# Layer 0's chunk pipeline with two of eight products on VectorE, and new orders ahead of and behind it

## The chip, the cores and the metric

One core of a Trainium2 chip runs the whole program. The metric is the device time of one execution in microseconds, the median of several runs. The profile is of one such execution; its times are counted from the start of its span. Engine names in its rows: PE is TensorE's matmuls and PEld its weight loads, DVE is VectorE, ACT is ScalarE, POOL is GpSimd, SP is SyncE, which issues the DMAs; a "q" behind a name is that engine's instruction queue.

## The reference

Two layers, each a gated state-space mixer on a context and then a gated feed-forward. Layer 0's feed-forward is a mixture of 8 experts, of which two are chosen for all tokens by the sum of the router's logits; layer 1's has a Walsh-Hadamard transform on its hidden values, which the kernel folds into W2.

```python
x = x + tanh(g_xattn[0]) * xattn0(ctx, layernorm(x))
x = x + tanh(g_ffn[0])   * moe0(layernorm(x))
x = x + tanh(g_xattn[1]) * xattn1(ctx, layernorm(x))
x = x + tanh(g_ffn[1])   * ffn1(layernorm(x))

def xattn(ctx, z):                       # 4 batches, 512 steps, 512 channels, 16 states
    u = silu(causal_conv4(in_proj_w @ ctx) + conv_b)
    dt_lo, B, C = split(x_proj_w @ u)
    delta = softplus(dt_proj_w @ dt_lo + dt_proj_b)
    state = state * exp(delta * A) + (delta * u) * B      # step by step
    y = sum_n(state * C) + D * u
    return y * silu(z)

def moe0(x):
    logits = x @ gate_w.T
    sel = top_2(logits.sum(over tokens))
    return sum_k softmax(logits[:, sel])_k * (gelu(x @ w1[sel_k] + b1) @ w2[sel_k] + b2)
```

## The kernel before

Each engine has one instruction stream written out by hand, with waits on semaphores. It goes through phases, closed by a barrier of all engines (`end_phase`, line 253).

Phase 1 is layer 0's mixer (4 batches, b), with the preparation of layer 1's mixer (u, delta, B and C, stored to memory), the normalised tokens for the experts, the router's logits and the Hadamard transform of W2 as side work. The channels are four tiles of 128 (a unit u is a batch and a tile), the 16 states go in eight chunks of two: 128 chunks m (STEPS), of which each is 1024 wide. For chunk m ScalarE makes exp(delta * A) (`exp_chunk`, line 1024, three buffers); TensorE makes q * B (q is delta * u) as matmuls of the turned q with diagonals of B (`bx`, line 644, PSUM banks 0 to 3, two chunks); VectorE scans (`scan0`, line 1343, four state buffers); GpSimd multiplies with C (`times_c`, line 1674); TensorE adds the turned product into the unit's bank 4 or 5 (`sum_states`, line 659). GpSimd also builds B's diagonals for each batch (`diag`, line 1664).

TensorE's order in a step m is: product of chunk m + 1, sum of chunk m - 3, and then `beside(b, s)`, which names by the step s = 0 to 31 of a batch the other work that follows. The other engines have a `beside` of their own behind their part of the chunk. This order is fixed by hand; an instruction that waits holds up all behind it on its engine. The side work's PSUM banks 6 and 7 are handed out in turn by `spare` (line 560): each use waits until the use two before is released. `j` counts preparations: j = 2b is layer 0's of batch b, 2b + 1 layer 1's. The preparation runs `in_proj`, `tap0` (ScalarE) and `taps` (VectorE, three per tile, line 1276), `silu_u`, `x_proj`, `copy_xd`, `dt_proj`, then the softplus as `soft_in` and `soft_out` (lines 932 and 948) with `chain_a`, `chain_b` and `chain_q` on VectorE (lines 1288 to 1303), then `turn_q` and `copy_q`. The Hadamard steps are a load, a matmul (line 633), a copy (16 bit halves from step 16 on) and a store.

The prologue does this preparation for j = 0 in one go (lines 729 to 739 on TensorE, 1117 to 1130 on ScalarE, 1414 to 1429 on VectorE). All engines first wait for `dma_par`, six small loads. SyncE issues all loads and stores in one queue (lines 374 to 475).

Behind the last chunk stand the last batch's normalisation, transposes, 16 bit split and logits (lines 748 to 754, 1135 to 1144, 1434 to 1448), the choice of experts, the router's softmax and the barrier. Phase 2 runs the experts on TensorE (`mm3`, line 758) with layer 1's scans on the other engines, there with q * B on VectorE (`b_times`, line 1496). Its first steps need the tokens (`xT`, line 485), the first expert's w1 in halves (`split_hi`, line 1175, and `lo_weights`, line 1515) and, ahead of the first GELU in ScalarE's queue, w2's upper half.

## Time and profile before

| what | us |
|---|---|
| median of 3 runs | 2058.33 (2058.17 to 2059.66) |
| the profiled execution | 2059.11 |
| its span | 2057.3 |
| layer 0's first scan starts | 57.66 |
| layer 0's last scan ends | 663.81 |
| first expert matmul | 712.36 |

Busy over the whole span: TensorE 1879.9 us (91%), VectorE 1446.2 (70%), ScalarE 1056.2 (51%), GpSimd 852.0 (41%). Busy shares are means over stages with different limits, so the stages have to be looked at one by one. In the rows, "xN" is a count, "idle before" the engine's idle time ahead of the instruction and what ended it, and a line number is that of the instruction in the kernel before.

### The profile page before, as it was taken

How to read it: one execution, taken by the hardware profiler on the slowest of the kernel's cores; microseconds unless marked ns; L12 is line 12 of the kernel's file. 1: busy time of each engine (PE TensorE's matmuls, PEld its weight loads, DVE VectorE, ACT ScalarE, POOL GpSimd, SP SyncE). 2: the span in 40 equal slices, each digit the busy share in tenths (PEclk: the TensorE clock that was granted, in tenths of full speed). 3: DMA queues.
4: the chain of work that ended last, by engine and by line, in shares of the span. 5: the costliest groups of instructions: out<-in, count | busy, mean ns of one | idle time of the engine just before them, and what ended most of it. 6: DMA issues, size and time to landing. Idle time of an engine off the chain costs nothing. (4 is left out here: it accounts for less than half of the span.)

```text
span 2057.3 us, 26522 instructions
## 1 busy us (share of the span) xinstructions
PE 1879.9 (91%) x10322; PEld 1131.5 (55%) x10322; DVE 1446.2 (70%) x1385; ACT 1056.2 (51%) x1428; POOL 852.0 (41%) x398
## 2 busy tenths in 40 slices
PE   3998998898989389999999999999929999999999
PEld 1777777776878245555555555555524444444444
DVE  3677776776776389999999999999974444523333
ACT  3776785776675355555555555555433232321222
POOL 1679579568668044555555555555500000000000
PEclk8999998998999599999999999999969999999999
DMA  5113314313312541152217112511022121031111
GB/s 165 66 45 123 110 35 133 124 45 95 104 43 73 196 182 57 57 194 93 78 56 277 57 59 82 219 57 57 26 87 82 62 82 42 19 103 62 61 61 41
DMA packets 92576, 185.69 MB, mean 90 GB/s; under 512 B 10994, under 2 KB 27634, under 8 KB 88370
## 3 DMA queue, kind: packets, MB, share of 16 engines
q1 hardware_dynamic: 92466, 184.20, 25.6%
q8 instruction: 72, 1.18, 0.2%
q14 instruction: 38, 0.31, 0.0%
HBM read 152.32 MB, written 31.85 MB: 90 GB/s over the span
## 5 line engine op out<-in xcount | busy, mean ns | idle before, releaser
L761 PE MATMUL ps<-pool 128*128 128x512 f16 x3840 | 856.5, 381 | 25.2 <-DMA pool<-xT 19.7
L761 PEld LDWEIGHTS ps<-pool 128*128 128x128 f16 x3840 | 377.0, 98 | 453.6 <-issue 27.4
L1753 POOL TENSOR_TENSOR sc<-sc,bc 128x1024 f32<-128x1024 f32 x128 | 301.9, 2358 | 378.0 <-DVE pool L1531 255.3
L1679 POOL TENSOR_TENSOR sc<-sc,bc 128x1024 f32<-128x1024 f32 x128 | 316.1, 2474 | 173.1 <-DVE sc L1349 172.7
L1349 DVE TENSOR_TENSOR_SCAN sc<-sc,ps 128x1024 f32<-128x1024 f32 x128 | 291.5, 2280 | 83.6 <-PE ps L676 73.7
L656 PEld LDWEIGHTS ps<-bc,x_sb 128*128 128x128 f32 x2048 | 260.0, 203 | 65.8 <-issue 47.7
L1513 DVE TENSOR_TENSOR_SCAN sc<-sc,ps 128x1024 f32<-128x1024 f32 x128 | 292.1, 2282 | 4.7 <-issue 0.4
L656 PE MATMUL ps<-bc,x_sb 128*128 128x128 f32 x2048 | 271.5, 289 | 10.3 <-DVE sc L1349 9.1
L1160 ACT ACTIVATE sc<-pt,negA 128x511 f32<-128x511 f32 x256 | 163.7, 710 | 168.4 <-DVE sc L1513 151.0
L1032 ACT ACTIVATE sc<-x_sb,negA 128x511 f32<-128x511 f32 x256 | 169.9, 713 | 82.6 <-DVE sc L1349 82.2
L1506 DVE TENSOR_TENSOR ps<-pt,bc 128x1024 f32<-128x1024 f32 x128 | 184.5, 1441 | 18.0 <-DMA bc<-bc 14.3
L1250 ACT ACTIVATE bc<-ps 128x512 f32<-128x512 f32 x64 | 38.2, 597 | 275.2 <-PE ps L761 275.1
L761 PE MATMUL ps<-bc,pool 128*128 128x512 f16 x768 | 176.2, 379 | 1.8 <-DVEq L255 1.8
L761 PE MATMUL ps<-bc 128*128 128x512 f16 x768 | 176.2, 379 | 0.0
L1634 DVE SCALAR_TENSOR_TENSOR pool<-ps,bc 128x512 f32<-128x512 f32 x64 | 44.2, 691 | 186.7 <-ACT bc L1250 186.7
L1168 ACT ACTIVATE pool<-ps,b1s 128x512 f32<-128x512 f32 x128 | 87.8, 686 | 158.9 <-PE ps L761 135.0
L676 PE MATMUL ps<-ident,sc 128*128 128x128 f32 x1024 | 134.8, 276 | 0.0
L761 PEld LDWEIGHTS ps<-bc 128*128 128x128 f16 x768 | 75.1, 98 | 90.6
L761 PEld LDWEIGHTS ps<-bc,pool 128*128 128x128 f16 x768 | 75.0, 98 | 90.0 <-issue 2.2
L676 PEld LDWEIGHTS ps<-ident,sc 128*128 128x128 f32 x1024 | 118.8, 143 | 0.5 <-issue 0.5
L782 PE MATMUL ps<-ident,sc 128*128 128x128 f32 x832 | 111.8, 273 | 1.8 <-POOL sc L1753 1.6
L782 PEld LDWEIGHTS ps<-ident,sc 128*128 128x128 f32 x832 | 98.2, 140 | 23.6 <-POOL sc L1753 1.9
(144 smaller groups left out, 1971.2 us busy)
## 6 DMA issues: line engine op xcount, KB each, us to landing
pool<-in_w SPq DMA_DIRECT2D x33, 1024.0 KB, 5.4
bc<-bc SPq DMA_DIRECT2D x32, 1024.0 KB, 9.7
bc<-bc SPq DMA_DIRECT2D x32, 512.0 KB, 4.4
pool<-in_W1T SPq DMA_DIRECT2D x9, 1024.0 KB, 7.5
bc<-in_W3T SPq DMA_DIRECT2D x9, 1024.0 KB, 9.6
pt<-prep SPq DMA_DIRECT2D x16, 512.0 KB, 6.3
pool<-w2h SPq DMA_DIRECT2D x16, 512.0 KB, 4.8
pool<-in_inw SPq DMA_DIRECT2D x8, 512.0 KB, 3.7
```

The source lines that it names most:

```text
L656: last = mm(bank[2 * (m % 2) + n][:, k * P:k * P + P], qT[:, u % ET, k, :], diagB[:, NS * c + n, k, :], start=True, stop=True)
L676: last = mm(bk[:, k * P:k * P + P], h0[:, m % NH, n, k * P:k * P + P], ident[:, :], is_transpose=True, start=False, stop=True, skip_group_ ...
L761: ins = mm(out, wt[a], tok[b], start=(first and m == 0), stop=(last_k and m == 2))
L782: last = mm(bk[:, t * P:t * P + P], h1[:, m % NH1, n, t * P:t * P + P], ident[:, :], is_transpose=True, start=False, stop=True, skip_group ...
L1032: last = A(dA0[:, m % ND, n, 1:], delta0[:, et, 1:], ACT.Exp, scale=negA[0][:, et, NS * c + n:NS * c + n + 1])
L1160: last = A(dA1[:, m % ND1, n, 1:], pt[:, u % 2, 1, 1:], ACT.Exp, scale=negA[1][:, u % ET, NS * c + n:NS * c + n + 1])
L1168: A(h32[:, f % 2], bank[f % 2][:, :], ACT.Gelu_apprx_tanh, bias=b1s[:, k * FT + f:k * FT + f + 1], scale=1 / (S_X * S_W)).then_inc(h_full, 1)
L1349: V.tensor_tensor_scan(flat(h0[:, m % NH]), flat(dA0[:, m % ND]), ps[:, o:o + 2 * L], 0.0, ALU.mult, ALU.add).then_inc(scan_done, 1)
L1506: V.tensor_tensor(bx1, pt[:, u % 2, 2:3, :].to_broadcast([P, NS, L]), bc[:, 0, NS * c:NS * c + NS, :], ALU.mult).then_inc(bx1_done, 1)
L1513: V.tensor_tensor_scan(flat(h1[:, m % NH1]), flat(dA1[:, m % ND1]), flat(bx1), 0.0, ALU.mult, ALU.add).then_inc(scan1_done, 1)
L1679: G.tensor_tensor(h0[:, m % NH, :, :], h0[:, m % NH, :, :], cb0[:, NS * c:NS * c + NS, :], ALU.mult).then_inc(c_done, 1)
L1753: ins = G.tensor_tensor(h, h, bc[:, 1, NS * c:NS * c + NS, :], ALU.mult)
```

## The change

In chunks 2 and 5 of each unit (BY_V) the product q * B is made by VectorE: B's rows of these chunks are loaded to all partitions as C's are (`load_b`), GpSimd multiplies u and delta into q in place in u's buffer (`make_q0`, after D * u has been added by `d_times_u`, now a step of its own), and VectorE multiplies (`b_times0`) into the PSUM banks that the matmuls used. `times_c` of the chunk ahead waits for that product. Diagonals of these chunks are no longer built.

Each engine gets a second list, `before(b, s)`, ahead of its part of the step (on TensorE between product and sum, on ScalarE ahead of the exponentials), and all lists and SyncE's queue are written anew. The softplus chain is rounded in another order: ScalarE writes 1 + e into `lv` ahead of the logarithm, and VectorE has four steps as before.

In the prologue the parameters have a semaphore of their own, TensorE starts on context and in_proj weights, in_proj takes four banks, SiLU and x_proj go tile by tile, and the Tanh of the gates comes later. Behind the last chunk the four tiles are normalised, turned and their logits made in turn with buffers and banks of their own, and the low halves of the tokens follow the choice of experts. The first loads of phase 2 (both units' delta and u, the first B and C, both halves of `xT`) are issued ahead of the choice; w1's split comes behind two chunks of exponentials, w2's behind the third GELU.

The diff, cut:

```diff
+    BY_V = (2, 5)
+    BY_PE = tuple(c for c in range(NCH) if c not in BY_V)
+    n_v = lambda m: len(BY_V) * (m // NCH) + sum(c <= m % NCH for c in BY_V)
+    n_pe = lambda m: len(BY_PE) * (m // NCH) + sum(c <= m % NCH for c in BY_PE)
+    q0 = lambda u: ring[:, (2 * (u // ET)) % 3, u % ET, :]
...
+        def load_b(b, c):
+
+
+            if b:
+                sp.wait_ge(bd_done, n_v(NCH * (ET * b - 1) + c))
+            if c == BY_V[0]:
+                sp.wait_ge(c_out, 16 * b + 16)
+            src = d["bc0"][b:b + 1, NS * c:NS * c + NS, :].rearrange("o n t -> o (n t)")
+            sp.dma_start(flat(bb0[:, NS * c:NS * c + NS, :]), src.to_broadcast([P, NS * L])).then_inc(b_in[c], 16)
...
-            sp.dma_start(par[l][:, :, :], d[f"par{l}"].rearrange("p (e n) -> p e n", e=ET)).then_inc(dma_par, 16)
+            sp.dma_start(par[l][:, :, :], d[f"par{l}"].rearrange("p (e n) -> p e n", e=ET)).then_inc(par_in, 16)
...
         for c in range(NCH):
             load_c(0, c)
+            if c in BY_V:
+                load_b(0, c)
...
+            next_had(8 * b)
+            if more:
+                load_inw(j0)
             load_dtw(j1)
-            next_had(8 * b)
+            next_had(8 * b + 1)
...
+                load_b(b + 1, 2)
+                load_c(b + 1, 0)
...
+            store_u1(b)
+            if more:
+                load_c(b + 1, 3)
+                load_c(b + 1, 4)
+                load_inw(j0 + 1)
+                load_c(b + 1, 5)
+                load_c(b + 1, 6)
+                load_c(b + 1, 7)
...
-        store_xT(NB - 1)
+
+        sp.wait_ge(d1_out, 32 * NB)
+        for n in range(2):
+            sp.dma_start(pt[:, n, 0:2], d["prep1"][0, 0:2, n].rearrange("a p t -> p a t")).then_inc(pt_in1[n], 16)
+        sp.wait_ge(u1_out, 16 * NB)
+        sp.wait_ge(xT_out, 32 * HB)
+        sp.dma_start(xT[0], d["xT"][0, 0].rearrange("(k p) t -> p k t", p=P)).then_inc(xT_in, 16)
+        sp.wait_ge(bc1_out, 16)
+        LAST0 = NCH * (NB * ET - 1)
+        sp.wait_ge(c_done, LAST0 + 2)
+        sp.wait_ge(bx_done, n_pe(LAST0 + 1))
+        sp.wait_ge(bd_done, n_v(LAST0 + 1))
+        for a in range(2):
+            src = d["bc1"][0:1, DS * a:DS * a + CH, :].rearrange("o n t -> o (n t)")
+            sp.dma_start(flat(bc[:, a, 0:CH, :]), src.to_broadcast([P, CH * L])).then_inc(bc_in[0], 16)
+        sp.wait_ge(bd_done, n_v(STEPS - 1))
+        sp.dma_start(xT[1], d["xT"][0, 1].rearrange("(k p) t -> p k t", p=P)).then_inc(xT_in, 16)
         sp.wait_ge(sel_ready, 1)
         sp.dma_start(d["sel"], topi[0:1, :]).then_inc(sel_out, 16)
         sp.wait_ge(sel_out, 16)
         up_weights(sp.value_load(d["sel"][0:1, 0:1], min_val=0, max_val=E - 1), 0, 0)
+        store_xT(NB - 1)
...
+            if hf:
+                sp.wait_ge(up_done, 64 * hf + CR_UP)
+            for a in range(2 if hf else 0):
+                sp.dma_start(xT[a], d["xT"][hf, a].rearrange("(k p) t -> p k t", p=P)).then_inc(xT_in, 16)
...
         def in_proj(j, et):
-            bk = spare(("in", j, et), conv_done, ET * j + et + 1)
+            if j:
+                bk = spare(("in", j, et), conv_done, ET * j + et + 1)
+            else:
+                bk = use_bank[("in", 0, et)] = bank[et]
...
 
             u, c = m // NCH, m % NCH
-            if c == 0:
+            if c in BY_V:
+                return
+            if c == BY_PE[0]:
                 pe.wait_ge(qT_ready, u + 1)
             if u % ET == 0:
-                pe.wait_ge(diag_done, NCH * (u // ET) + c + 1)
...
+        def d_times_u(u):
...
             b, et = u // ET, u % ET
             bk = bank[4 + u % 2]
...
+            if u == 0:
+                pe.wait_ge(diag0_ready, 1)
+            if u >= 2:
+                pe.wait_ge(gated, u - 1)
+            if et == 0:
+                pe.wait_ge(u_done, 2 * b + 1)
+            for k in range(TT):
+                last = mm(bk[:, k * P:k * P + P], ring[:, (2 * b) % 3, et, k * P:k * P + P], diagD0[:, et, :],
+                          start=(k == 0), stop=True, skip_group_check=True)
+            last.then_inc(du_done, 1)
+
+        def sum_states(m):
...
+            if s == 23:
+                if more:
+                    x_proj(j0, 0)
+                    x_proj(j0, 1)
...
         for et in range(ET):
             in_proj(0, et)
-        x_proj(0, 0)
-        x_proj(0, 1)
+
+        bk = spare(("xp", 0), xd_done, 1)
+        pe.wait_ge(xpw_in, 16)
+        for k in range(ET):
+            if k < ET - 1:
+                pe.wait_ge(u_first, k + 1)
+            else:
+                pe.wait_ge(u_done, 1)
+            last = mm(bk[0:48, :], xpw[:, k, :], ring[:, 0, k, :], start=(k == 0), stop=(k == ET - 1))
+        last.then_inc(xp_done, 1)
+        pe.wait_ge(dma_par, 16 * 4)
         turn_b(0)
         dt_proj(0, 0)
         dt_proj(0, 1)
+        d_times_u(0)
         turn_q(0, 0)
         turn_q(0, 1)
...
             sum_states(m)
+
+        pe.wait_ge(scan_done, STEPS)
         for t in range(TT):
-            turn_x(NB - 1, t)
-            if t:
-                logits(NB - 1, t - 1)
-        logits(NB - 1, TT - 1)
+            pe.wait_ge(xn_done, TT * (NB - 1) + t + 1)
+            turn(bank[t], zn4[t], xt_done)
+        for f in freed[-2:]:
+            pe.wait_ge(*f)
+        for t in range(TT):
+            if t == 0:
+                pe.wait_ge(gated, NB * ET - 1)
+            if t == TT - 1:
+                pe.wait_ge(gated, NB * ET)
+            pe.wait_ge(xf_done, TT * (NB - 1) + t + 1)
+            for k in range(KD):
+                last = mm(lg_bank[t][:, 0:E], xTf4[:, t, k, :], gwT[:, k, :], start=(k == 0), stop=(k == KD - 1))
+            last.then_inc(lg_done, 1)
...
-        act.wait_ge(dma_par, 16 * 6)
-        A(gates[:, :], gates[:, :], ACT.Tanh).then_inc(gates_ready, 1)
+        act.wait_ge(par_in, 16 * 2)
...
             own.link(A(flat(ev), flat(ev), ACT.Exp, scale=-1.0))
+            if l == 0:
+
+                if b:
+                    act.wait_ge(d1_out, 32 * b)
+                A(flat(lv), flat(ev), ACT.Identity, bias=onec[:, 0:1]).then_inc(round_done, 1)
             if l:
...
             tap0(0, et)
-        silu_u(0)
+        for et in range(ET):
+            act.wait_ge(conv_done, et + 1)
+            A(ring[:, 0, et, :], ring[:, 0, et, :], ACT.Silu).then_inc(*((u_first if et < ET - 1 else u_done), 1))
...
         copy_q(0, 1)
+        act.wait_ge(dma_par, 16 * 4)
+        A(gates[:, :], gates[:, :], ACT.Tanh).then_inc(gates_ready, 1)
...
         for t in range(TT):
-            copy_x(NB - 1, t)
-            if t + 2 < TT:
-                norm_x(NB - 1, t + 2)
+            A(zn4[t], x_of(NB - 1, t), ACT.Identity, bias=shift[:, t:t + 1], scale=rstd[:, t:t + 1]).then_inc(xn_done, 1)
...
+        act.wait_ge(dA1_zero, 1)
+        for c in range(2):
+            exps(c)
         split_hi(w1_in, 16, w1g[:, 0], stage, up_done, CR_UP, w1_hi)
-        act.wait_ge(dA1_zero, 1)
-        for c in range(ND1):
-            exps(c)
...
                 w = 4 * j + k
-                split_hi(w2_in, 16 * w + 16, w2g[:, 0], stage, down_done, 8 * w + CR_DOWN, w2_hi)
+                if w:
+                    split_hi(w2_in, 16 * w + 16, w2g[:, 0], stage, down_done, 8 * w + CR_DOWN, w2_hi)
...
                         gelu(w, k, g, f)
+                        if w == 0 and g == 0 and f == 2:
+                            split_hi(w2_in, 16, w2g[:, 0], stage, down_done, CR_DOWN, w2_hi)
+                            for c in range(2, ND1):
+                                exps(c)
...
         def chain_a(j, h):
 
 
+            dve.wait_ge(round_done, 2 * j + h + 1)
+            own.link(V.scalar_tensor_tensor(out=flat(lv), in0=flat(lv), scalar=-1.0, in1=flat(ev), op0=ALU.add, op1=ALU.subtract))
+            own.link(V.tensor_tensor(flat(rv), flat(rv), flat(lv), ALU.subtract))
+
+        def chain_b(j, h):
+
+
+            to = flat(delta0[:, 2 * h:2 * h + 2, :])
             dve.wait_ge(sp_done, 2 * j + h + 1)
-            to = flat(delta0[:, 2 * h:2 * h + 2, :])
-            V.tensor_tensor(to, to, flat(rv), ALU.add).then_inc(relu_added, 1)
...
-            to = flat(delta0[:, 2 * h:2 * h + 2, :])
+            own.link(V.tensor_tensor(to, to, flat(rv), ALU.add))
             V.tensor_tensor(flat(ev), to, flat(ring[:, j % 3, 2 * h:2 * h + 2, :]), ALU.mult).then_inc(chain_done, 1)
...
+        def b_times0(m):
+
+
+            u, c = m // NCH, m % NCH
+            if c == BY_V[0]:
+                dve.wait_ge(q0_ready, u + 1)
+            if u % ET == 0:
+                dve.wait_ge(b_in[c], 16 * (u // ET) + 16)
+            dve.wait_ge(scan_done, m - 1)
+            V.tensor_tensor(v(ps, 2 * L * (m % 2), NS * L, "p (n t) -> p n t", n=NS), q0(u).rearrange("p (o t) -> p o t", o=1).to_broadcast([P, NS, L]),
+                            bb0[:, NS * c:NS * c + NS, :], ALU.mult).then_inc(bd_done, 1)
 
         def scan0(m):
             dve.wait_ge(dA_done, m + 1)
-            dve.wait_ge(bx_done, m + 1)
+            if m % NCH in BY_V:
+                dve.wait_ge(bd_done, n_v(m))
+            else:
+                dve.wait_ge(bx_done, n_pe(m))
...
+            if s == 4:
+                taps(j1, 0)
+            if s == 5:
+                taps(j1, 1)
             if s == 11:
                 gate(ET * b)
-            if 15 <= s <= 18 and more:
-                taps(j0, s - 15)
+            if s == 12:
+                if b:
+                    moments_x(b - 1)
+            if s == 13:
+                if b>=2:
+                    hadamard_lo(8 * b + 2)
...
+                    hadamard_lo(8 * b - 1)
+            if s == 2:
+                if b:
+                    invert0(b)
+            if s == 3:
+                chain_a(2 * b, 1)
+            if s == 4:
+                if b>=2:
+                    hadamard_lo(8 * b + 0)
+                if b:
+                    gate(ET * b - 1)
+                chain_b(2 * b, 1)
+            if s == 5:
+                taps(j1, 2)
+                taps(j1, 3)
+            if s == 7:
+                if b>=2:
...
+            if s == 28:
                 if more:
                     chain_a(j0, 0)
-                gate(ET * b + 2)
-            if s == 28:
-                if more:
                     chain_b(j0, 0)
-                    chain_q(j0, 0)
                 if b:
...
         for m in range(STEPS):
+            b, s = m // (ET * NCH), m % (ET * NCH)
+            before(b, s)
             scan0(m)
-            b, s = m // (ET * NCH), m % (ET * NCH)
+            if (m + 1) % NCH in BY_V:
+                b_times0(m + 1)
             beside(b, s)
...
         for t in range(TT):
-            lo_x(NB - 1, t)
-            copy_logits(NB - 1, t)
+            dve.wait_ge(xt_done, TT * (NB - 1) + t + 1)
+            V.tensor_copy(xTf4[:, t, :, :], bank[t][:, :].rearrange("p (k t) -> p k t", k=KD)).then_inc(xf_done, 1)
+        for t in range(TT):
+            n = TT * (NB - 1) + t
+            dve.wait_ge(lg_done, n + 1)
+            V.tensor_scalar(logit[:, n, :], lg_bank[t][:, 0:E], 1 / S_X, None, ALU.mult).then_inc(lg_copied, 1)
...
         V.max_index(topi[:, :], top[:, :], lsum[:, :]).then_inc(sel_ready, 1)
+        for t in range(TT):
+            dve.wait_ge(xhi_done, TT * (NB - 1) + t + 1)
+            V.tensor_tensor(xTs[:, 1, :, t * P:t * P + P], bank[t][:, :].rearrange("p (k t) -> p k t", k=KD), xTs[:, 0, :, t * P:t * P + P],
+                            ALU.subtract).then_inc(xlo_done, 1)
...
-                            if c == 0:
+                            if c == (2 if w == 0 else 0):
                                 lo_weights(w2_hi, w + 1, w2g, w2_lo)
...
+        def make_q0(u):
+
+
+            b, et = u // ET, u % ET
+            gp.wait_ge(du_done, u + 1)
+            gp.wait_ge(chain_done, 4 * b + et // 2 + 1)
+            G.tensor_tensor(q0(u), q0(u), delta0[:, et, :], ALU.mult).then_inc(q0_ready, 1)
 
         def times_c(m):
             u, c = m // NCH, m % NCH
             if u % ET == 0:
                 gp.wait_ge(cb_in[c], 16 * (u // ET) + 16)
             gp.wait_ge(scan_done, m + 1)
+            if (m + 1) % NCH in BY_V:
+                gp.wait_ge(bd_done, n_v(m + 1))
             G.tensor_tensor(h0[:, m % NH, :, :], h0[:, m % NH, :, :], cb0[:, NS * c:NS * c + NS, :], ALU.mult).then_inc(c_done, 1)
...
+            if s == 26:
+                if more:
+                    diag(b + 1, 1)
+            if s == 28:
+                if more:
+                    diag(b + 1, 3)
...
+            if s == 24:
+                delta1_b(2 * b + 1, 1)
+                if more:
+                    diag(b + 1, 0)
+            if s == 26:
+                if more:
+                    make_q0(ET * b + 4)
...
+            if s == 31:
+                if more:
+                    diag(b + 1, 6)
+                add_x(ET * b + 2)
+                if more:
+                    diag(b + 1, 7)
+
...
+        make_q0(0)
         for m in range(STEPS):
             b, s = m // (ET * NCH), m % (ET * NCH)
-            if b == 0 and s + 2 < NCH:
+            before(b, s)
+            if b == 0 and s + 2 in BY_PE:
                 diag(0, s + 2)
             times_c(m)
```

The `before` and `beside` lists not shown hold the same steps at other places: TensorE's in_proj of j1 at 2 and 4 (three of them), x_proj of j1 at 10 and 12, of j0 at 23, Hadamard matmuls at 3, 6, 10, 15, 23, 26, 29 and 31; ScalarE's `soft_in` at 0, 13, 21 and 25 and `soft_out` at 1, 13, 22 and 27; VectorE's moments of z at 0 and of x at 12, taps of j0 at 16, 18 and 19.

## Rows read from the trace of the kernel before

**Rows 1.** Stretches: loop, tail, expert phase (us busy and count by engine, clock, DMA, GB/s).

```profile
57.66:663.81 606.15, 547.62 (x3720) 449.51 (x3718) 443.93 (x356) 432.81 (x587) 445.61 (x195) 0.95 0.26 83
663.81:726.07 62.26, 23.77 (x103) 16.82 (x103) 19.91 (x55) 21.95 (x29) 4.93 (x4) 0.61 0.60 220
726.07:1496.98 770.91, 766.36 (x4008) 408.70 (x4008) 718.22 (x576) 428.37 (x581) 395.52 (x191) 1.00 0.27 100
```

**Rows 2.** Stretches: the four quarters of batch 2 in layer 0's loop.

```profile
357.88:400.13 42.25, 37.82 (x251) 30.40 (x250) 34.09 (x42) 27.42 (x38) 23.45 (x11) 0.96 0.39 127
400.13:441.20 41.07, 36.92 (x236) 28.54 (x235) 28.96 (x23) 32.60 (x45) 23.92 (x10) 0.96 0.18 56
441.20:479.83 38.63, 36.99 (x230) 28.48 (x230) 26.36 (x23) 31.65 (x40) 26.18 (x13) 0.91 0.13 39
479.83:525.60 45.77, 35.81 (x257) 32.05 (x255) 30.18 (x21) 24.94 (x38) 41.19 (x19) 0.89 0.46 144
```

**Rows 3.** The page's costliest groups: busy us, mean ns, idle before.

```profile
L1679 POOL TENSOR_TENSOR sc<-sc,bc 128x1024 f32<-128x1024 f32 x128 | 316.1, 2474 | 173.1 <-DVE sc L1349 172.7
...
L656 PE MATMUL ps<-bc,x_sb 128*128 128x128 f32 x2048 | 271.5, 289 | 10.3 <-DVE sc L1349 9.1
...
L1160 ACT ACTIVATE sc<-pt,negA 128x511 f32<-128x511 f32 x256 | 163.7, 710 | 168.4 <-DVE sc L1513 151.0
```

**Rows 4.** Timeline in batch 2 (start us, us, engine, what, idle before).

```profile
397.34 2.46 DVE L1308 BATCH_NORM_STATS2 bnst<-x_sb 128x6 f32<-128x512 f32 x4
...
511.93 2.07 PE L642 MATMUL ps<-sc,pool 128*128 128x512 f32 x2 [6.01 <-DVE pool L1330]
```

**Rows 5.** By line, ns min/median/max: layer 1's product with B; a layer 0 chain step.

```profile
L1506 DVE TENSOR_TENSOR ps<-pt,bc x128: 1218/1354/2284, 719.5 to 1485.6; 128x1024 f32<-128x1024 f32 x128
...
L1299 DVE TENSOR_TENSOR x_sb<-x_sb,pt x8: 1224/1226/3251, 49.8 to 575.8; 128x1024 f32<-128x1024 f32 x8
```

**Rows 6.** DMA issues of the first 10 us: KB each, us to landing.

```profile
pool<-in_inw SPq DMA_DIRECT2D x1, 512.0 KB, 5.3
```

**Rows 7.** Timeline of the prologue.

```profile
2.20 0.46 SPq L288 DMA_DIRECT2D pool<-in_inw  x1
...
14.05 5.85 PE L582 MATMUL ps<-pool 128*128 128x512 f32 x8 [14.05 <-DMA gwT<-in_gwT]
...
18.77 4.54 DVE L1282 SCALAR_TENSOR_TENSOR pool<-ps,par,pool 128x511 f32<-128x511 f32 x6 [2.92 <-ACT pool L906]
...
28.54 1.91 ACT L911 ACTIVATE pool<-pool 128x2048 f32<-128x2048 f32 x1 [1.08 <-DVE pool L1282]
...
30.59 6.03 PE L594 MATMUL ps<-pool 128*48 128x512 f32 x8 [5.25 <-ACT pool L911]
...
42.53 1.06 ACT L951 ACTIVATE pt<-pt 128x1024 f32<-128x1024 f32 x1
...
51.04 1.22 DVE L1303 TENSOR_TENSOR pt<-x_sb,pool 128x1024 f32<-128x1024 f32 x1
```

**Rows 8.** Timeline of the tail and the start of the expert phase.

```profile
678.17 1.87 PE L630 MATMUL ps<-gwT,pool 128*128 128x8 f32 x8 [1.05 <-DVE pool L1330]
...
689.52 1.88 PE L630 MATMUL ps<-gwT,pool 128*128 128x8 f32 x8 [1.41 <-DVE pool L1330]
...
695.71 0.43 SPq L462 DMA_DIRECT2D pool<-in_w  x1
...
698.54 0.92 SPq L478 DMA_DIRECT2D x_sb<-z  x2
...
700.90 1.91 ACT L1179 ACTIVATE pool<-pool 128x2048 f16<-128x2048 f32 x1 [4.89 <-DMA pool<-in_w]
...
702.91 2.29 DVE L1518 SCALAR_TENSOR_TENSOR pool<-pool 128x2048 f16<-128x2048 f32 x1 [4.45 <-ACT pool L1179]
...
712.36 8.18 PE L761 MATMUL ps<-pool 128*128 128x512 f16 x24 [19.70 <-DMA pool<-xT]
...
726.07 13.34 PE L761 MATMUL ps<-pool 128*128 128x512 f16 x48 [5.53 <-ACT pool L1168]
```

525 lines of the change are left out of this document (324 added, 201 removed).

## Prediction

> **What bounds the kernel now.** I read the busy times by stage first. Layer 0's loop of 128 chunks takes 606.15 us, TensorE busy for 547.62 of them, the other three engines for 433 to 446; between the loop's last scan and steady work in the expert phase lie 62.26 us with TensorE busy for only 23.77; in the expert phase TensorE is busy for 766.36 of 770.91 us [rows 1]. The change touches what lies ahead of the expert phase's steady part; whatever is won there moves the rest forward whole.
>
> Then the loop by quarters (8 chunks) of batch 2 [rows 2]: 42.25, 41.07, 38.63 and 45.77 us, 167.72 together. TensorE is busy for 37.82, 36.92, 36.99 and 35.81 of them. So it is the longest engine in three quarters; in the last one GpSimd is (41.19). But no quarter takes its longest engine's time: sum of the longest 152.9, 14.8 us are stall. The stalls are orders in the queues, as where a Hadamard matmul waits 6.01 us because VectorE, busy with the step-size chain, has not released one of the two spare banks; its two matmuls then take 2.07 us [rows 4].
>
> **The loop.** Removed: in two of eight chunks TensorE's product of q with the diagonals of B. 128 of them take 271.5 us, 2.12 each [rows 3]; 32 go: 67.9 us of TensorE's 547.62. GpSimd loses 8 of its 32 diagonal builds and gains 16 multiplications q0 of half the size, about even. Added: 32 VectorE products, 1024 wide, output in PSUM. Layer 0 shows none; layer 1's same form took 1.218 us at least, 1.354 in the median, 2.284 at most [rows 5]. I take 1.3, because GpSimd's multiplication with C of the same step is made to wait for the product, so that only the tail of an earlier one can collide: 41.6 us, VectorE 443.9 + 41.6 = 485.5. TensorE comes to 479.7. A product costs no less than 1.2; at 2.28 each it would be 73 us.
>
> What the new wait costs: GpSimd's multiplication of the chunk ahead starts one product (1.3 us) later, and behind it in GpSimd's queue are the step-size additions, the diagonals, the adds into x. Four chunks of state buffers stand between that multiplication and the scan that needs its sum, so one delay of 1.3 us is hidden; GpSimd is busy for 23 to 26 us in three of the four quarters [rows 2]. In the last quarter, 41.19, it is not hidden by GpSimd itself but by those buffers: q0 of the next batch stands ahead of the multiplication of chunk 27 and waits for VectorE's chain after chunk 28. That wait comes out at some 7 us; the multiplication then still lands before the scan four chunks later wants it, by about 3 us. If that cover fails, it is up to 7 us in each of three batches.
>
> VectorE's operations with two SBUF inputs lengthen beside GpSimd: 1.226 us in the median, 3.251 at worst, in the step-size chain [rows 5]. The Trainium skill (SBUF — State Buffer, Who interferes with whom) says that a VectorE instruction with two SBUF inputs and a GpSimd one that reads SBUF exclude each other, the second waiting for the whole first; that rule speaks against this change, and what it would do is rival (d). The trace agrees in part: 2.284 and 3.251 are such meetings, the 1.354 median in layer 1, where GpSimd is also made to wait, has next to none.
>
> Now the quarters again with the work moved, batch 2, from [rows 2]. Each quarter loses two products, 4.2 us of TensorE, and adds 2.6 to VectorE. Quarter 1: VectorE 34.09 + 2.6 + the chain's four steps of 1.23 (moved here from quarter 2) - 2.5 (x's moments, 2.46 [rows 4], moved to quarter 2) = 39.1; TensorE 33.6. Quarter 2: VectorE 28.96 + 2.6 - 4.9 + 2.5 - 0.7 (a Hadamard low half, moved to quarter 3) = 28.5; TensorE 32.7; ScalarE 32.60 stays. Quarter 3: VectorE 29.0, TensorE 32.8, ScalarE 31.7. Quarter 4: VectorE 33.5 with one more low half, TensorE 31.6, GpSimd about 38.5, which trails behind in its buffers as above. Longest: 39.1 + 32.7 + 32.8 + 33.5 = 138.1 (GpSimd's trailing counted, 143.1), against 167.72 now. So quarter 1 gains little, because VectorE takes TensorE's place as its bound; quarters 2 and 4 gain most.
>
> How much stall comes back? I followed the new queues through one batch with the rows' durations: the Hadamard, in_proj and turn steps now stand behind the releases that they need, and I found single waits of 1 to 4 us, mostly on ScalarE's exponentials, whose engine is now near 32 us in quarters 2 and 3. I put 7 to 10 us of stall on 138.1: 147 us for batch 2, 12% less. The other three batches (606.15 - 167.72 = 438.43) have fewer steps beside the chunks in the first and the last, where quarter 1 may even lose; I take 9%: 399. Loop 546, gain 60; bounds: 0 (all stall returns) and 17% (no stall: 138.1/167.72), 103.
>
> **The prologue.** TensorE starts at 14.05, when the last of six small loads is in; it will start on the in_proj weights, issued at 2.20 and 5.3 us to landing [rows 6, 7]: 7.5, so 6.5 earlier. The 12 taps run from 18.77, six in 4.54 us, 0.757 each, and with two banks they stop between; the SiLU starts at 28.54. With four banks: from 12.3 for 9.1, end 21.4, 7.1 saved. SiLU: 1.91 whole, only the last quarter's 0.6 remains: 1.3. x_proj's eight matmuls take 6.03 after the SiLU; six now run under the taps: 4.5. Step-size chain: from the exponential's end (43.59) to q (52.26) seven steps in 8.67; two of them now run beside ScalarE's table load and logarithm: 2 x 1.24 = 2.5. Sum 15.4; Tanh, moved behind the copies of q, costs 0.2 to 0.5. The loads of B and C follow the earlier store by the same 13 us and two more of half a MB fit before their first use. 15, between 10 and 17.
>
> **The tail.** Four rounds of transpose, copies and logits are serial: the first logits start at 678.17, the fourth at 689.52 [rows 8]. After: all four transposes first, some 2 us more than two of them, so logits from 680, 1.87 each at TensorE's low clock: fourth at 685.6, 3.9 earlier; at the full clock, half of that time each, 6.8. I take 5.3. The expert's w1 load goes out at 690.4 instead of 695.71 and lands by 695.6 (5.2 as now). VectorE's four low-half subtractions (some 0.7 each, an estimate from 1.226 for twice the width [rows 5]; 2.8) move behind the choice of experts, the phase ends 2.5 earlier, at 696.0. ScalarE then does four exponentials of 0.71 [rows 3], the weights' high half (1.91), VectorE the low half (2.29): 703.1. TensorE starts at 712.36 now, because it waits for 2 MB of xT loads behind the x tiles; these are in by then. 9.3 earlier. It then stops for 5.53 us until 726.07, as the first GELU stands behind w2's split; that split moves behind the third GELU: 5.5 more, if b1, issued behind two 1 MB loads, lands within some 12 us. Sum 14.8; between 7 (b1 or w1 late) and 18.
>
> **Sum.** 60 + 15 + 14.8 = 89.8 off the profiled 2059.11 (span 2057.3 + 1.8 around it): 1969.3. The median of the runs is 0.8 under the profiled run: 1969.
>
> **Rivals.** (a) The stalls stay: the loop gives 0 to 30 instead of 60, as the in-order queues only change their waits. For it: TensorE was busy for 90% and still 14.8 us of batch 2 were stall, and now TensorE (480) and VectorE (485) stand level, with the others within 11%. Against it: the largest stalls seen are of one kind, a bank or a DMA late, and those steps moved. 2058 - 29.8 - 16 = 2012.
>
> (b) It packs well: the loop comes near its longest engine, 606 - 92: 1937. For it, batch 0's first quarters are nearly gapless; against it, VectorE and GpSimd collide.
>
> (c) Slower. TensorE, now waiting for VectorE, runs at the low clock. Its place is quarter 1, where TensorE has 33.6 us of work in 39.1. The row after the 6.01 us of idle shows the price: two matmuls in 2.07, and the granted clock of that quarter is 0.89, against 1.00 in the expert phase [rows 1, 2, 4]. With 480 us of TensorE work, the loop passes 606 + 29.8 = 636, where nothing is gained in all, once a third of that work runs at 1.2 GHz (480 x 1.33); at 40% it takes 672: 2094. Against it: clock 0.95 over the loop, so a tenth at most is slow now. By the Trainium skill (TensorE: Matmul & The Clock Gate, Part 1) the low clock is the default and activity lifts it; the idle row agrees, and TensorE with less to do is nearer to it.
>
> (d) The products and GpSimd's multiplications shut each other out: each of the 32 waits for one of 2.47 us [rows 3], 79 us on VectorE and none hidden, so the loop gains 60 - 79 = -19: 2058 - 29.8 + 19 = 2048. For it, the worst row of layer 1; against it, the median there [rows 5] and the new wait.
>
> (e) The tail's loads hide its gain: b1 or w2 late, 8 us less: 1977, inside the forecast.
>
> **How the numbers follow.** Forecast (with e): loop gain 35 to 80, 1946 to 1996, chance 0.62. (a) 0.18, (b) 0.12, (c) 0.04, (d) 0.02, all gains cancelling 0.02. About 0.2% (4 us) is what a measurement of this kernel tells from no change. Range: down into (b) and up to the middle of (a), 1940 to 2012: left out are half of (a)'s upper part, some of (b), (c) and (d). Faster 0.94, same 0.02, slower 0.04.
>
> **What would show it.** Loop 530 to 570 between first and last scan; TensorE's product x1536 instead of x2048 instructions; a VectorE product x32 near 1.3 us; TensorE busy about 480, VectorE 485 to 495; quarter 1 no shorter than now, quarters 2 and 4 shorter by 5 to 12. First scan near 42.7. Expert phase's first matmul 9 us nearer to the last scan, without the 5.53 us stop. Wrong if the product's mean passes 1.7, if the clock in the loop falls under 0.85, or if GpSimd's wait for q0 shows up as scans waiting for sums.

## The result, and the profile after

The changed kernel takes 1995.01 us (median of 4 runs, 1991.39 to 1997.19) against 2058.25 of the kernel before beside it (4 runs): ratio 0.9693, 95% interval 0.9673 to 0.9713. It is faster by 63 us where 89 were forecast. The profiled execution took 1993.08, its span is 1991.3 against 2057.3, so 66.0 less. The span divides by stages:

| stage | before | after | gain | forecast |
|---|---|---|---|---|
| up to layer 0's first scan | 57.66 | 42.55 | 15.1 | 15 |
| layer 0's loop | 606.15 | 564.90 | 41.2 | 60 |
| last scan to the first expert matmul | 48.55 | 41.13 | 7.4 | 9.3 |
| first expert matmul to layer 1's first matmul | 26.89 | 23.61 | 3.3 | 5.5 |
| all behind it | | | -1 | 0 |

So the prologue came out as worked out, the loop gave 19 us less, the start of the expert phase 4 less. The loop first, by batches. These are windows of the kernel before, its four batches and the first quarter (8 chunks) of batch 0 (us from and to, length, then busy us and count of PE, PEld, DVE, ACT, POOL, the granted clock, DMA share, GB/s):

```profile
57.66:196.65 138.99, 130.18 (x886) 104.11 (x885) 105.86 (x67) 103.32 (x141) 114.16 (x50) 0.98 0.23 77
196.65:357.88 161.23, 144.67 (x965) 118.21 (x964) 115.45 (x98) 117.53 (x159) 119.84 (x54) 0.94 0.29 96
357.88:525.60 167.72, 147.55 (x965) 119.47 (x964) 119.59 (x105) 116.61 (x157) 114.74 (x51) 0.93 0.30 94
525.60:663.81 138.21, 125.22 (x907) 107.72 (x905) 103.03 (x89) 95.36 (x131) 96.87 (x43) 0.96 0.19 59
...
57.66:89.70 32.04, 30.89 (x203) 24.00 (x201) 26.38 (x20) 23.96 (x35) 25.74 (x12) 1.00 0.20 68
```

and of the kernel after: the loop, its four batches, the first quarter of batch 0, the four quarters of batch 2.

```profile
42.55:607.45 564.90, 499.64 (x3208) 387.86 (x3207) 497.00 (x389) 450.12 (x603) 447.73 (x202) 0.95 0.29 92
...
42.55:181.04 138.49, 123.34 (x761) 94.71 (x760) 113.21 (x76) 107.83 (x143) 106.06 (x49) 0.94 0.23 72
181.04:328.08 147.04, 130.50 (x838) 100.65 (x837) 132.02 (x106) 120.16 (x161) 117.14 (x54) 0.95 0.31 104
328.08:475.50 147.42, 132.57 (x838) 101.32 (x837) 131.91 (x113) 120.51 (x161) 116.02 (x53) 0.94 0.35 114
475.50:607.45 131.95, 113.23 (x777) 91.18 (x776) 119.86 (x97) 101.62 (x138) 108.50 (x49) 0.96 0.24 77
...
42.55:83.65 41.10, 31.90 (x179) 23.66 (x178) 34.48 (x26) 30.09 (x41) 27.48 (x13) 0.91 0.12 40
...
328.08:370.64 42.56, 36.39 (x208) 25.31 (x207) 41.24 (x40) 32.58 (x43) 33.75 (x16) 0.92 0.45 155
370.64:402.51 31.87, 31.09 (x205) 23.17 (x204) 29.75 (x26) 30.15 (x39) 22.47 (x11) 1.00 0.24 75
402.51:437.01 34.50, 30.17 (x199) 24.63 (x198) 30.75 (x25) 29.13 (x38) 28.29 (x14) 0.95 0.13 37
437.01:475.50 38.49, 34.92 (x231) 28.20 (x230) 30.16 (x25) 28.65 (x43) 31.52 (x16) 0.91 0.53 171
```

The reader is to see two things. VectorE (497.00) has drawn level with TensorE (499.64), against 443.93 and 547.62 in [rows 1]; in quarter 1 of batch 2 VectorE fills 41.24 of 42.56 us. And the batches gained unevenly: 0.5, 14.2, 20.3 and 6.3 us. That is the order of what TensorE had stood idle in each of them before (138.99 - 130.18 = 8.8, then 16.6, 20.2 and 13.0), but this idle time is not what was given back: over the loop it rose, from 58.5 us (606.15 - 547.62) to 65.3, while TensorE's busy time fell by 48.0.

VectorE's instructions by line (ns minimum/median/maximum): the product, the scan, a tap and a step of the chain.

```profile
L1557 DVE TENSOR_TENSOR ps<-pool,bc x32: 1206/1480/3367, 46.9 to 597.1; 128x1024 f32<-128x1024 f32 x32
...
L1569 DVE TENSOR_TENSOR_SCAN sc<-sc,ps x128: 2255/2286/2289, 42.5 to 605.2; 128x1024 f32<-128x1024 f32 x128
...
L1482 DVE SCALAR_TENSOR_TENSOR pool<-ps,par,pool x96: 720/748/751, 12.5 to 513.0; 128x511 f32<-128x511 f32 x32, 128x510 f32<-128x510 f32 x32, 128x509 f32<-128x509 f32 x32
...
L1493 DVE TENSOR_TENSOR pt<-pt x8: 1224/1226/3257, 33.0 to 492.3; 128x1024 f32<-128x1024 f32 x8
```

A scan and a tap read one wide operand from SBUF and one from PSUM (a tap also one number per channel); their durations are constant to 2 and 4%. The product and the chain step read both from SBUF; they reach 2.8 and 2.7 times their shortest.

The page's group of the product, over all 32 (busy us, mean ns):

```profile
L1557 DVE TENSOR_TENSOR ps<-pool,bc 128x1024 f32<-128x1024 f32 x32 | 53.1, 1660 | 0.0
```

The timeline of the start of the expert phase (start us, us; in brackets the idle time before and what ended it):

```profile
632.49 0.43 SPq L493 DMA_DIRECT2D pool<-in_w  x1
632.97 1.05 SPq L364 DMA_DIRECT2D xT<-pool  x2
...
636.76 0.87 DVE L1746 TENSOR_SCALAR yt<-ident,par 128x128 f32<-128x128 f32 x4
...
641.58 2.55 ACT L1355 ACTIVATE sc<-pt,negA 128x511 f32<-128x511 f32 x4 [6.41 <-SPq L263]
...
648.58 15.74 PE L909 MATMUL ps<-pool 128*128 128x512 f16 x60 [19.02 <-DVE pool L1790]
...
663.64 2.56 ACT L1355 ACTIVATE sc<-pt,negA 128x511 f32<-128x511 f32 x4
...
668.25 4.10 PE L909 MATMUL ps<-pool 128*128 128x512 f16 x12 [3.93 <-ACT pool L1363]
672.19 1.05 PE L925 MATMUL ps<-yt,pt 128*128 128x128 f32 x8
```

w1's load (632.49) goes out 25.0 us behind the last scan's end (607.45), where it was 31.9 [rows 8]; 5.3 sooner had been forecast. But ScalarE is released at 641.58, by SyncE's queue, 4 us after VectorE's last step of the phase (636.76 + 0.87): SyncE waits for the stores of the last tokens, issued at 632.97. And TensorE, which starts at 648.58, still stops for 3.93 us ahead of 668.25, behind 60 matmuls. Layer 1's first matmul is the last row here; in the kernel before it was this one:

```profile
739.25 1.05 PE L777 MATMUL ps<-yt,pt 128*128 128x128 f32 x8
```

### The profile page after: what moved, and what is told of

It reads as the page before. It is cut to its first block and busy times, and to the rows that moved or that the text cites. A ratio compares the mean times of both kernels' runs of the same rounds, so it can differ in the third digit from the quotient of the medians.

```text
span 1991.3 us, 25623 instructions
## 1 busy us (share of the span) xinstructions
PE 1828.7 (92%) x9810; PEld 1071.0 (54%) x9810; DVE 1501.6 (75%) x1421; ACT 1074.5 (54%) x1445; POOL 854.8 (43%) x406
## 5 line engine op out<-in xcount | busy, mean ns | idle before, releaser
L2075 POOL TENSOR_TENSOR sc<-sc,bc 128x1024 f32<-128x1024 f32 x128 | 301.9, 2358 | 383.8 <-DVE pool L1803 261.1
L1569 DVE TENSOR_TENSOR_SCAN sc<-sc,ps 128x1024 f32<-128x1024 f32 x128 | 291.6, 2281 | 59.2 <-PE ps L737 42.7
L1961 POOL TENSOR_TENSOR sc<-sc,bc 128x1024 f32<-128x1024 f32 x128 | 306.6, 2408 | 45.2 <-DVE sc L1569 27.9
L711 PEld LDWEIGHTS ps<-bc,x_sb 128*128 128x128 f32 x1536 | 193.8, 204 | 47.9 <-issue 20.1
L711 PE MATMUL ps<-bc,x_sb 128*128 128x128 f32 x1536 | 203.8, 289 | 16.7 <-DVE sc L1569 12.2
L1450 ACT ACTIVATE bc<-ps 128x512 f32<-128x512 f32 x64 | 38.2, 597 | 275.4 <-PE ps L909 275.3
L737 PEld LDWEIGHTS ps<-ident,sc 128*128 128x128 f32 x1024 | 116.2, 142 | 27.9 <-issue 17.3
L1803 DVE SCALAR_TENSOR_TENSOR pool<-pool 128x512 f16<-128x512 f32 x128 | 85.2, 683 | 34.2 <-ACT pool L1368 34.2
```

The source lines that it names most:

```text
L711: last = mm(bank[2 * (m % 2) + n][:, k * P:k * P + P], qT[:, u % ET, k, :], diagB[:, NS * c + n, k, :], start=True, stop=True)
L737: last = mm(bk[:, k * P:k * P + P], h0[:, m % NH, n, k * P:k * P + P], ident[:, :], is_transpose=True, start=False, stop=True, skip_group_ ...
L1569: V.tensor_tensor_scan(flat(h0[:, m % NH]), flat(dA0[:, m % ND]), ps[:, o:o + 2 * L], 0.0, ALU.mult, ALU.add).then_inc(scan_done, 1)
L1961: G.tensor_tensor(h0[:, m % NH, :, :], h0[:, m % NH, :, :], cb0[:, NS * c:NS * c + NS, :], ALU.mult).then_inc(c_done, 1)
L2075: ins = G.tensor_tensor(h, h, bc[:, 1, NS * c:NS * c + NS, :], ALU.mult)
```

## The experiments

Each kernel is the changed one with the edit shown. Ratios are to the kernel before, run on the same chip, with their 95% interval; the loop is read from the profiled execution. For comparison: the change itself has 0.9693 (0.9673 to 0.9713), a loop of 564.9 and 41.1 us from the last scan to the first expert matmul. The kernel with another order of ScalarE at the start of the expert phase has the change's loop as it is, and took 564.3 for it. In kernels with the change's prologue the first scan started at 41.7 to 43.8.

### Without the product on VectorE

```diff
-    BY_V = (2, 5)
+    BY_V = ()
...
-                make_q0(ET * b + 1)
...
+            if s == 27:
+                if more:
+                    diag(b + 1, 2)
...
+                    diag(b + 1, 5)
```

The product, q0, the loads of B's rows and the waits that go with them are left out; TensorE makes all eight products with diagonals, so all is still computed.

> All of the change stays except the product on VectorE: BY_V is empty, TensorE makes all eight products, GpSimd builds 8 more diagonals and no q0, the loads of B's rows go. It parts the loop's measured gain of 41 us (606.15 to 564.91) into the product and the new orders. Theory 1, the product carries it: TensorE is busy for 565 again (499.6 + 67.9) and sets the pace, the loop takes 590 to 606. Theory 2, the orders carry it (the waits that stood in the queues went): the loop takes 565 to 580. Prologue (first scan 42.5) and the way from the last scan to the first expert matmul (41.1) stay in both. VectorE without 53 us of products: 444.

Measured 2025.03 us, ratio 0.9852 (0.9831 to 0.9873). The loop, and one step of VectorE's chain in it by line:

```profile
41.66:640.73 599.07, 545.44 (x3719) 441.08 (x3719) 477.63 (x357) 450.61 (x603) 443.53 (x194) 0.95 0.25 82
...
L1496 DVE TENSOR_TENSOR x_sb<-x_sb,pt x7: 1199/3012/3255, 63.2 to 533.0; 128x1024 f32<-128x1024 f32 x7
```

Theory 1 holds: the loop is 7.1 us shorter than before by the new orders, and the product with what belongs to it brings the other 34.2. One number was not expected: without 53 us of products VectorE has only 19.4 less to do, because its chain steps lengthened (the four of them from 42.7 us in the loop to 71.4). The step shown takes 3.01 us in the median; in the kernel before it took 1.23 [rows 5]. With the product, GpSimd's q0 went too; why that matters the third experiment shows, and for its sake the two parts, 34 and 7, are not sharp. By batches the orders give -11.5, 2.9, 10.3 and 5.4 us, the product 12.0, 11.3, 10.0 and 0.9: in batch 0 it is not the product that fails to gain.

### GpSimd without the wait for the product

```diff
             gp.wait_ge(scan_done, m + 1)
-            if (m + 1) % NCH in BY_V:
-                gp.wait_ge(bd_done, n_v(m + 1))
             G.tensor_tensor(h0[:, m % NH, :, :], h0[:, m % NH, :, :], cb0[:, NS * c:NS * c + NS, :], ALU.mult).then_inc(c_done, 1)
```

> GpSimd's multiplication with C no longer waits for VectorE's product of the chunk ahead; nothing of the data needs that wait. Theory 1, the wait keeps the two apart: without it the product's mean rises from 1.66 to 2.2 us or more, VectorE has 18 us more, the loop takes 570 to 585. Theory 2, the wait only holds GpSimd up (it sat idle for 17.2 us at that place): the product stays near 1.66, sums come sooner, the loop takes 555 to 563.

Measured 1986.36 us, ratio 0.966 (0.9635 to 0.9684). The loop, and the product by line:

```profile
43.59:602.80 559.21, 496.61 (x3207) 385.00 (x3207) 491.80 (x389) 450.06 (x603) 458.80 (x202) 0.95 0.29 93
...
L1557 DVE TENSOR_TENSOR ps<-pool,bc x32: 1204/1512/2486, 48.0 to 592.5; 128x1024 f32<-128x1024 f32 x32
```

Theory 2: the product does not get longer without the wait (1.51 us in the mean), the loop is 5.7 us shorter. The interval of the whole time overlaps that of the change. The wait guards only against the multiplication of the chunk ahead. In the trace of the change 11 of the 32 products met nothing on GpSimd and took 1.21; 19 took over 1.4, and beside each of them GpSimd was at work, ten times on the multiplication of an earlier chunk that was late, otherwise on diagonals, q0, layer 1's step-size additions and the adds into x. The run was also 3 us shorter behind the last scan (38.2), which I don't count to the edit: its 32 logits' matmuls took 3.84 us where the change's took 6.83, at a granted clock of 0.71 in the 25 us behind the last scan where the change has 0.61, and w1's load went out 22.0 us behind that scan instead of 25.0.

### The next batch's first q0 later

```diff
-            if s == 26:
-                if more:
-                    make_q0(ET * b + 4)
...
             if s == 30:
                 if more:
+                    make_q0(ET * b + 4)
                     diag(b + 1, 4)
```

> The next batch's first q0 goes from behind GpSimd's chunk 26 to behind its chunk 30, past VectorE's step-size chain that it waited for (20.1 us in three batches, 6.9 the longest). Theory 1, that wait held up the sums and so the scans: the last quarters of batches 0 to 2 (35.3, 36.4, 38.5) get 2 to 4 us shorter each, the loop takes 553 to 560. Theory 2 (the prediction's), four chunks of state buffers hide it: the loop stays within 2 us of 564.9. Theory 3, diagonals and q0 then come too late for the next batch's first products: quarter 1 of the next batches gets longer by 2 to 4 us.

Measured 2006.34 us, ratio 0.9753 (0.9736 to 0.977): 11 us slower than the change, the loop 577.6. All three theories had the mechanism wrong. The last quarter of batch 2 now takes 45.36 us (38.49 with the change), and the timeline shows why. VectorE's product and four chain steps, then GpSimd beside them:

```profile
466.44 2.78 DVE L1557 TENSOR_TENSOR ps<-pool,bc 128x1024 f32<-128x1024 f32 x1
469.14 2.93 DVE L1492 SCALAR_TENSOR_TENSOR pt<-pt 128x1024 f32<-128x1024 f32 x1
472.10 3.25 DVE L1493 TENSOR_TENSOR pt<-pt 128x1024 f32<-128x1024 f32 x1
475.39 2.17 DVE L1500 TENSOR_TENSOR x_sb<-x_sb,pt 128x1024 f32<-128x1024 f32 x1
477.59 1.23 DVE L1501 TENSOR_TENSOR pt<-x_sb,pool 128x1024 f32<-128x1024 f32 x1
...
468.08 2.90 POOL L1942 TENSOR_TENSOR bc<-ident,pool 128x1024 f32<-128x1024 f32 x1
470.95 3.32 POOL L1961 TENSOR_TENSOR sc<-sc,bc 128x1024 f32<-128x1024 f32 x1
474.23 2.24 POOL L1980 TENSOR_TENSOR x_sb<-x_sb,pool 128x512 f32<-128x512 f32 x1
```

The same stretch of the change, where GpSimd stands still in its wait for the chain (first and last of VectorE's five steps, which take 1.21 to 1.23 each):

```profile
456.48 1.21 DVE L1557 TENSOR_TENSOR ps<-pool,bc 128x1024 f32<-128x1024 f32 x1
...
461.37 1.23 DVE L1501 TENSOR_TENSOR pt<-x_sb,pool 128x1024 f32<-128x1024 f32 x1
...
462.74 1.27 POOL L1952 TENSOR_TENSOR pool<-pool,x_sb 128x512 f32<-128x512 f32 x1 [6.87 <-DVE pt L1501]
```

Five steps take 12.4 us beside GpSimd and 6.1 alone. GpSimd's own lengthen too, by about 1 us each: the diagonal from 1.9 to 2.90, the multiplication from 2.36 to 3.32. Each waits for the other in turn. So the wait of 6.87 us was no cost but a shield: it kept GpSimd out of SBUF while VectorE had a run of steps with two SBUF inputs. The last quarters of batches 0 to 2 are longer by 5.7, 7.7 and 6.9 us; the first quarters behind them give back 3.0, 1.8 and 2.9, since a chain step there no longer meets GpSimd (3.25 to 1.22 in batch 2).

### The second and third q0 at other places

The last result gives a new theory, that waits of this kind are shields; this run tests it at another place.

```diff
+            if s == 6:
+                make_q0(ET * b + 1)
...
-            if s == 11:
-                make_q0(ET * b + 2)
...
-            if s == 2:
-                make_q0(ET * b + 1)
             if s == 12:
                 add_x(ET * b + 0)
+                make_q0(ET * b + 2)
```

> GpSimd's q0 of the second unit goes from behind chunk 2 of the batch to ahead of chunk 6, that of the third from ahead of chunk 11 to behind chunk 12. The former kept GpSimd waiting for 7.1 us in batch 2 (for TensorE's D * u), the latter for 3.3. Theory 1, such a wait is a shield (with the last run's 4b + 4 moved, VectorE's chain collided with GpSimd's multiplications and the loop took 12.7 us more): now the product of chunk 5 and the chain's second half (1.21 to 1.23 us each now) meet GpSimd and take up to 3.3, quarter 1 of batches 1 to 3 gets 2 to 5 us longer, the loop takes 570 to 582. Theory 2, GpSimd's wait holds up the sums: quarter 1 gets 2 to 5 us shorter, the loop takes 548 to 560.

Measured 2005.85 us, ratio 0.9748 (0.9733 to 0.9763), loop 577.7. The product of batch 2's chunk 2, and GpSimd beside it in the timeline:

```profile
339.32 7.43 DVE L1557 TENSOR_TENSOR ps<-pool,bc 128x1024 f32<-128x1024 f32 x1
...
338.32 1.94 POOL L1942 TENSOR_TENSOR bc<-ident,pool 128x1024 f32<-128x1024 f32 x1
340.19 1.29 POOL L1980 TENSOR_TENSOR x_sb<-x_sb,pool 128x512 f32<-128x512 f32 x1
341.42 1.94 POOL L1942 TENSOR_TENSOR bc<-ident,pool 128x1024 f32<-128x1024 f32 x1
343.29 2.37 POOL L1961 TENSOR_TENSOR sc<-sc,bc 128x1024 f32<-128x1024 f32 x1
```

Quarter 1 of batches 1 to 3 is longer by 4.3, 7.6 and 4.4 us (48.6, 50.2 and 47.9). Theory 1 holds for the moved steps: the chain's second half took 2.43 and 2.17 us in batch 2, and its two steps together lengthened by 2.8, 2.2 and 2.2 us in batches 1 to 3. That is under half of what the three quarters lost. The rest is VectorE's waiting in batches 1 and 3 (1.4 and 2.4 us more) and in batch 2 the product shown, 5.4 us longer. The product of chunk 5, which I had also named, stayed at 1.21, since GpSimd's wait for the product still stood there. The product of 7.43 us stands ahead of the moved steps of its batch; in the change it took 1.99 at that place, so its length is a matter of when it met GpSimd, and not of a wait taken away.

### Three products of eight

```diff
-    BY_V = (2, 5)
+    BY_V = (2, 5, 7)
```

with the load of that chunk's B behind the last load of C, and without its diagonal.

> VectorE makes three of eight products (chunks 2, 5 and 7). With none the loop took 599.1 us, with two 564.9: 17 for each chunk. TensorE then has 34 us less (466), VectorE 16 products of 1.66 more (524). Theory 1, VectorE is the bound with two already (497 busy in 564.9): the loop takes 565 to 590. Theory 2, TensorE's order still is: it falls by 17 again, to 545 to 552.

Measured 2004.7 us, ratio 0.9751 (0.9736 to 0.9766). The loop:

```profile
42.06:613.62 571.56, 476.58 (x2947) 360.67 (x2946) 518.46 (x405) 450.92 (x603) 441.74 (x198) 0.94 0.29 94
```

Theory 1: with 23 us less for TensorE and 21 more for VectorE the loop is 6.7 us longer. TensorE now stands idle for 95.0 us of the loop (65.3 with two products), so fewer matmuls no longer shorten it. That VectorE's collisions with GpSimd are paid for in time instead is likely, but not shown by this run.

### ScalarE's order at the start of the expert phase

```diff
-        for c in range(2):
-            exps(c)
         split_hi(w1_in, 16, w1g[:, 0], stage, up_done, CR_UP, w1_hi)
+        for c in range(ND1):
+            exps(c)
...
                             split_hi(w2_in, 16, w2g[:, 0], stage, down_done, CR_DOWN, w2_hi)
-                            for c in range(2, ND1):
-                                exps(c)
```

> Start of the expert phase: w1's split goes ahead of the exponentials, and all four chunks of exponentials ahead of the first GELU, where ScalarE sat idle for 8.0 us; w2's split stays behind the third GELU. Theory 1, ScalarE's order sets the start: the first expert matmul comes 2.5 us nearer to the last scan (41.1 to 38.6), and the stop of 3.93 us behind the first 60 matmuls goes, 4 to 7 us in all. Theory 2, the loads set it (w1, the z tiles): both stay within 1 us.

Measured 1988.13 us, ratio 0.9666 (0.9649 to 0.9684):

```profile
644.85 17.74 PE L909 MATMUL ps<-pool 128*128 128x512 f16 x72 [16.71 <-DVE pool L1788]
662.43 1.05 PE L925 MATMUL ps<-yt,pt 128*128 128x128 f32 x8
```

Theory 1: the first matmul comes 38.8 us behind the last scan (606.04), 2.3 nearer, and 72 matmuls run without the stop; layer 1's first sum comes 56.4 us behind the last scan instead of 64.7. Kernels with the change's order have that first matmul anywhere from 38.2 to 41.4 us behind the last scan, with the time at which w1's load goes out. Here it goes out at 25.0 as in the change, and from the end of the phase to the first matmul it takes 4.6 us instead of 7.0, so the 2.3 are the order's. All of those kernels keep the stop of 3.93. In the whole time the interval overlaps that of the change. Between the third and the fourth GELU of the change stand not only w2's split (1.89) but two chunks of exponentials (2.56) and two table loads (1.28 each), 7.0 us in all, while ScalarE had 8.0 us of idle ahead of the first GELU.

### Four edits together

GpSimd's wait for the product taken out and ScalarE's order as above, and two more:

```diff
         store_xT(NB - 1)
-        sp.wait_ge(xT_out, 32 * NB)
...
                 sp.wait_ge(up_done, 64 * hf + CR_UP)
+                sp.wait_ge(xT_out, 32 * NB)
...
         make_q0(0)
+        for c in (3, 4, 6):
+            diag(0, c)
...
-            if b == 0 and s + 2 in BY_PE:
-                diag(0, s + 2)
+            if b == 0 and s == 5:
+                diag(0, 7)
```

> Four edits in stretches that the trace tells apart: GpSimd's multiplication without the wait for the product (alone it gave a loop of 559.2); ScalarE's order at the start of the expert phase (alone: the first expert matmul 38.8 us behind the last scan instead of 41.1, the stop of 3.93 us down to 1.28); SyncE's wait for the last tokens' stores moved from the end of phase 1 to the load that needs them; in batch 0 the diagonals of chunks 3, 4 and 6 ahead of the loop, where GpSimd sat idle for 6.84 us. Theory on the barrier: all engines waited for SyncE's stores; without that the phase ends 3 us sooner and the first expert matmul comes 35 to 36 us behind the last scan. Rival: w1's load or its split sets it, it stays at 38 to 39. Theory on batch 0: its first quarter (41.1) is held up by a diagonal (3.8 us of TensorE's wait) and gets 2 to 4 us shorter; rival: VectorE's chain and taps set it, it stays within 1 us. All together 1980 to 1987 against 2058, or 1974 to 1980 where both theories hold.

Measured 1977.9 us (5 runs), ratio 0.9623 (0.9604 to 0.9642): faster than the change, whose interval lies above. Quarter 1 of batch 0, ScalarE's first step of the expert phase and TensorE's:

```profile
42.37:79.36 36.99, 30.33 (x179) 22.47 (x178) 34.05 (x27) 29.25 (x40) 23.19 (x11) 0.95 0.12 45
...
631.28 1.91 ACT L1374 ACTIVATE pool<-pool 128x2048 f16<-128x2048 f32 x1 [3.76 <-DMA pool<-in_w]
...
635.83 17.79 PE L909 MATMUL ps<-pool 128*128 128x512 f16 x72 [13.91 <-DVE pool L1788]
```

Both theories hold. The first matmul stands 36.0 us behind the last scan (599.81); ScalarE waits for w1's load now, no longer for SyncE's queue. And batch 0's first quarter is 4.1 us shorter: one diagonal on GpSimd had held up TensorE (3.81 us in the change) and all behind it. GpSimd's wait, taken out alone, had left this quarter at 41.1.

### A shield added

On top of the four edits:

```diff
+            if s == 1 and b:
+                gp.wait_ge(chain_done, 4 * b + 2)
```

in GpSimd's list ahead of its part of the step.

> The combination of four edits (loop 557.4, 1977.9 us) with one wait added: in batches 1 to 3 GpSimd waits ahead of chunk 1's multiplication until VectorE's second half of the step-size chain is done. In the combination one step of this chain took 3.26 us beside three of GpSimd's multiplications (1.22 alone), in each of the three batches. Theory 1, GpSimd's wait is a shield and four state buffers hide its lateness: that step takes 1.22, quarter 1 of batches 1 to 3 (43.8, 43.5, 43.3) gets 1.5 to 2.5 us shorter, the loop takes 550 to 553. Theory 2, the wait (some 14 us) is longer than the buffers cover: the scans of chunks 5 to 8 wait for sums and quarter 1 gets 1 to 6 us longer.

Measured 1975.91 us (5 runs, 1970.13 to 1983.61), ratio 0.9597 (0.9579 to 0.9616), an interval that overlaps that of the four edits: the comparison is open. The profiled execution (span 1981.8) is the slowest of the five. Its loop, the product of chunk 2 of batch 2, and the step that was to be shielded:

```profile
44.07:607.45 563.38, 497.00 (x3207) 389.49 (x3207) 492.87 (x389) 450.20 (x603) 446.90 (x200) 0.95 0.28 93
...
329.34 7.39 DVE L1555 TENSOR_TENSOR ps<-pool,bc 128x1024 f32<-128x1024 f32 x1
...
343.12 1.22 DVE L1491 TENSOR_TENSOR pt<-pt 128x1024 f32<-128x1024 f32 x1
```

The step took 1.22 to 1.23 us in all three batches. But quarter 1 of batches 1 to 3 is longer by 0.6, 4.0 and 3.3 us, and the loop takes 563.4 instead of 557.4: theory 1's 550 to 553 did not come. The product of chunk 2, ahead of the step, fell into a collision in batches 2 and 3 (7.39 and 5.44 us, 1.78 and 1.24 with the four edits), and theory 2's wait is there too: GpSimd stood still for 18.1 us in batch 2, and the scan of chunk 5 waited 1.50 us for a sum. So the shield does what it should for its step, but no gain of time is shown, and the profiled loop is 5.9 us longer.

## Why the prediction was right, and where it was short

**What bounds the loop, and batch 2.** 147 us were worked out for batch 2; it took 147.42, with 9.4 of stall, inside the 7 to 10. The longest engines' times by quarters were to be 39.1, 32.7, 32.8 and 33.5, and are 41.24, 31.09, 30.75 and 34.92: that they add up to 138.0 where 138.1 stood is luck, the errors cancel. The longest engine of quarter 4 is TensorE and not VectorE. Quarter 1 gained nothing, VectorE being its bound, and quarters 2 and 4 gained most (9.2 and 7.3), as forecast. Two slips in the working change nothing: quarter 3's VectorE leaves out the 0.7 us that quarter 2 handed over, and the upper bound of the loop's gain, 138.1/167.72, is 107 us and not 103.

**The three other batches.** This is the step that failed: "I take 9%: 399". They took 417.5. Batch 1 matches (146.7 by 9%, 147.04 measured); batch 0 was to take 126.5 and took 138.49, batch 3 was to take 125.8 and took 131.95. These two make 18.2 of the 19 us. The gain was carried over as a share of time, where the way that worked for batch 2, longest engine by quarters and stall on top, had to be gone for each batch. Done on both traces, it shows two different failures. In batch 0 the longest engines' times fell as they should, from 135.9 to 125.9 us in sum, but the stall, small before, rose from 3.1 to 12.6. In batch 3 these times did not fall at all (125.2 to 128.7, VectorE, ScalarE and GpSimd being the longest now), and its gain is stall alone (13.0 to 3.3). In batch 2 both fell (152.9 to 138.0, 14.8 to 9.4).

Over half of batch 0's stall stands in its first quarter (6.6 us), of which the prediction had said that it may even lose. It was nearly gapless before (30.89 us of TensorE in 32.04) and went to 41.10: the chain moved there from the second quarter, which got 7.2 shorter, and a diagonal held up 4.1 us, as the four edits show. TensorE's granted clock also fell there, from 1.00 to 0.91, and in the whole batch from 0.98 to 0.94.

**VectorE's product.** The term was 32 x 1.3 = 41.6 us; it measured 32 x 1.66 = 53.1. The reason given for 1.3, that GpSimd's multiplication waits for the product, was wrong: taking that wait out made neither the product longer nor the kernel slower. The mechanism that I had only as rival (d) is at work, at other places than there: VectorE's steps with two SBUF inputs and GpSimd's instructions take turns. It didn't cost 79 us, as in (d): 13 of the 32 products took 1.4 us or less, and the other 19 lost some 0.75 us each, not 2.47. Layer 1's median of 1.354, from which the 1.3 was taken, is not free of such meetings either: 106 of its 128 products took over 1.3 us, and each of these had a GpSimd instruction beside it.

The Trainium skill (SBUF — State Buffer, Who interferes with whom) has the rule: a VectorE instruction with two SBUF inputs contends with a GpSimd instruction that reads SBUF, one with a single SBUF input (outside VectorE's two-port modes) doesn't. The port pair that they share is an exclusive lock there, and of the two-port modes the Trainium skill says that who issues first keeps it for the whole instruction. The runs agree: 1.2 to 3.3 us for chain steps, 0.72 to 0.75 for taps, 2.26 to 2.29 for scans. That one VectorE step can lose several turns (7.43 beside four of GpSimd's) is in the runs alone.

**GpSimd's wait for q0.** I had it hidden by state buffers, with a risk of "up to 7 us in each of three batches". Its size was right (6.87), its sign wrong: the third experiment takes it away and loses 12.7 us of the loop.

**TensorE.** 480 us busy were forecast, 499.64 measured. The page's time of the product fell as worked out (271.5 to 203.8 us), but matmuls overlap their neighbours in the trace: in the loop before, the product's took 268.1 us, all others 316.4 and both together 547.6, so only 231.2 us were the product's alone, and a quarter of that is 57.8, not the 67.9 that the prediction took off; 56.4 went. The others rose by 8.4 us, and that is in_proj's, here in the loop before and after:

```profile
L582 PE MATMUL ps<-pool x112: 592/592/595, 66.3 to 553.8; 128*128 128x512 f32 x112
...
L635 PE MATMUL ps<-pool x112: 592/592/1222, 53.5 to 508.5; 128*128 128x512 f32 x112
```

Before, all 112 ran while the full clock was granted; after, 16 ran wholly at the lower level of 1.2 GHz (1.06 to 1.22 us each) and 6 partly, so their mean went from 593 to 686 ns and their busy time from 52.7 to 62.1 us. Rival (c) is out for the loop, whose mean clock is 0.95 as before; in batch 0 a part of it came (0.98 to 0.94).

**The prologue.** 42.55 for 42.7: TensorE from 7.68 (7.5), the twelve taps from 12.47 for 8.99 us (12.3 and 9.1). Kernels with the same prologue spread over 2.1 us, so that the sum agrees to 0.2 is chance.

**The start of the expert phase.** Two steps failed. "The phase ends 2.5 earlier": it ended 34.1 us behind the last scan instead of 34.7, because the stores of the last tokens were moved behind the choice of experts and SyncE closes the phase only when they have landed; I had counted VectorE's four subtractions, not the DMAs behind them. And the stop of 5.53 us was to go; 3.93 were left, since I had moved w2's split behind the third GELU in thought, and not the exponentials and table loads that the diff puts there with it. From the end of the phase to the first matmul it took 7.0 us, as worked out (7.1).

**The rivals.** The time is inside the forecast's own 1946 to 1996, at its upper end, and nearer to rival (a)'s 2012 than to 1969: the loop's gain of 41 lies between (a)'s 0 to 30 and the 60 taken. (a)'s reason, that the stalls stay, is in part true. Counted as the prediction counts it, by quarters, the loop's stall fell only from 42.4 to 34.7 us; the other 33.5 us of the gain come from the longest engines' times.

## What to carry to other kernels

Work out a gain stage by stage, and not as a share of the time: the same change gave 0.5, 14.2, 20.3 and 6.3 us in four batches. For each stage ask two things, what its longest engine will have to do and what happens to the waits; in a stage that ran without gaps, new waits can eat the whole gain, as in batch 0. Where matmuls overlap, take from the trace what a group fills alone, not its whole busy time. Before you move a wait out of an engine's queue, look at what the other engine does during it: here a wait of GpSimd beside a run of VectorE's two-input steps was worth more than it cost (12.7 us of the loop), while one beside a single product cost more than it was worth (5.7 us), and one put in for a single step showed no gain. And a phase that ends in a barrier ends with its last DMA, so a store moved behind something else can move the end of the phase with it.

## What the runs showed of the hardware that was not expected

A VectorE instruction can lose its turn several times: a product of 1.2 us took 7.43 while four of GpSimd's instructions (1.94, 1.29, 1.94, 2.37) ran back to back, and ended 1.09 us after the last of them; the shield's kernel has the same with 7.39. Both sides pay: the blocked GpSimd instructions lengthen by about 1 us, most of a VectorE step. With the same instructions in the same order around it, that product took 1.99 in the change and 1.78 with the four edits: who gets in first depends on when the two meet, so an edit elsewhere can lengthen a quarter by several us.
